# Second-stage grouped convolution as a two-output three-tap filter over 64x64 blocks

**Profiler page.** How to read it: one execution, slowest core, us unless ns; L and a number is a source line. 1 busy time by engine, 2 the same in 40 slices (tenths; PEclk the granted TensorE clock), 3 DMA queues, 4 the chain that set the end, 5 groups by cost and what they waited for, 6 DMA issues and landing times.

```text
span 548.2 us, 13985 instructions
## 1 busy us (share of the span) xinstructions
PE 533.6 (97%) x5717; PEld 457.7 (83%) x5717; DVE 250.8 (46%) x461; ACT 123.1 (22%) x289; POOL 155.4 (28%) x79
## 2 busy tenths in 40 slices
PE   5899999999999999999999999999999999999997
PEld 4677887878877989898898988989989889898896
DVE  4478888787756543423323234232342322423321
ACT  5633443443443411110101101011011010110110
POOL 0039757667666581010110101101011010110100
PEclk9999999999999999999999999999999999999999
DMA  8795556555776173031230411403213022140101
GB/s 316 266 358 199 169 200 206 183 192 189 177 262 162 51 225 113 9 121 48 74 116 3 120 73 47 120 14 106 89 31 120 38 81 95 25 120 39 39 39 38
DMA packets 38776, 66.80 MB, mean 122 GB/s; under 512 B 4384, under 2 KB 25056, under 8 KB 38752
## 3 DMA queue, kind: packets, MB, share of 16 engines
q1 hardware_dynamic: 38528, 66.09, 37.2%
q10 hardware_dynamic: 224, 0.36, 0.3%
HBM read 49.64 MB, written 16.79 MB: 121 GB/s over the span
## 4 chain that ended last, share of the span: by engine, by line
PE 96%; DVE 1%; ACT 1%; issue 1%; DMA 0%; DVEq 0%; ACTq 0%
PE bank L587 53%; PE bank L491 22%; PE bank L566 8%; PE bank L626 4%; PE bank L425 4%; PE bank L438 2%; PE bank L467 2%; DVE parts L915 1%; DMA cst<-in_consts 0%; PE bank L448 0%; PE bank L455 0%; PE bank L619 0%; PE bank L473 0%; DVE y_t L908 0%; DVE y_t L886 0%
## 5 line engine op out<-in xcount | busy, mean ns | idle before, releaser
L587 PE MATMUL bank<-early,parts 128*128 128x320 f32 (+1 forms) x1152 | 206.6, 337 | 0.0
L587 PEld LDWEIGHTS bank<-early,parts 128*128 128x128 f32 x1152 | 184.6, 188 | 16.6
L491 PE MATMUL bank<-late,parts 128*128 128x512 f32 x512 | 128.7, 403 | 1.5 <-ACT parts L728 1.5
L1113 POOL TENSOR_TENSOR work<-work,bias_bc 128x1024 f32<-128x1024 f32 x16 | 38.0, 2377 | 274.9 <-DMA work<-x_scratch 274.9
L491 PEld LDWEIGHTS bank<-late,parts 128*128 128x128 f32 x512 | 93.3, 190 | 22.0 <-ACT parts L728 1.7
L587 PE MATMUL bank<-late,parts 128*128 128x512 f32 x384 | 94.1, 394 | 0.0
L587 PEld LDWEIGHTS bank<-late,parts 128*128 128x128 f32 x384 | 70.9, 188 | 16.0
L728 ACT ACTIVATE parts<-y_t 128x512 fp32r<-128x512 f32 x64 | 39.7, 633 | 104.0 <-DVE y_t L998 72.7
L915 DVE TENSOR_TENSOR parts<-y_t,parts 128x512 fp32r<-128x512 f32 x64 | 56.3, 881 | 12.4 <-ACT parts L728 11.0
L1069 POOL TENSOR_TENSOR work<-work 128x512 f32<-128x512 f32 x32 | 46.8, 1464 | 45.7 <-DVE work L923 44.5
L1019 DVE TENSOR_TENSOR qk<-bank,qk 128x256 f32<-128x256 f32 x16 | 6.8, 425 | 102.1 <-ACT qk L813 102.1
(11 more groups left out here) (91 smaller groups left out, 346.1 us busy)
## 6 DMA issues: line engine op xcount, KB each, us to landing
xs<-in_x SPq DMA_DIRECT2D x16, 512.0 KB, 3.5
work<-in_x SPq DMA_DIRECT2D x16, 512.0 KB, 3.3
x_scratch<-work SPq DMA_DIRECT2D x16, 512.0 KB, 3.1
raw<-x_scratch SPq DMA_DIRECT2D x128, 64.0 KB, 3.0
work<-x_scratch SPq DMA_DIRECT2D x16, 512.0 KB, 3.7
out_tokens<-work SPq DMA_DIRECT2D x15, 512.0 KB, 2.7
stage<-in_wearly SPq DMA_DIRECT2D x8, 576.0 KB, 4.3
row_bc<-token_rows_scratch SPq DMA_DIRECT2D x30, 64.0 KB, 3.2
```

Source lines behind the costliest of these rows:

```text
L491: last = mm(bank[4 + h][:, :], parts[:, p, a, c, :], signs[:, c, h * HALF:(h + 1) * HALF], start=(k % 16 == 0), stop=(k % 16 == 15))
L587: return mm(dst, parts[:, p, a, c, :], w(b, c), start=(k == 0), stop=(close and k == 23))
L1113: g.tensor_tensor(resid[:, p, :], resid[:, p, :], bias_bc[:, :], ALU.add).then_inc(resid_ready, 1)
```

**Starting point.**

| | before |
| --- | --- |
| time, median of 3 runs | 550.84 us (550.22 to 552.04) |
| profiled execution | 550.01 us, span 548.2 us |
| TensorE matmul (PE) busy | 533.6 us, 97% |
| VectorE (DVE) busy | 250.8 us, 46% |
| GpSimd (POOL) busy | 155.4 us, 28% |
| ScalarE (ACT) busy | 123.1 us, 22% |
| convolution, share of the chain that ended last | 8% |

**Task.**

```python
def _L1_cond_ref(x, c, weight, c_weight, bias):
    # x (32, 64, 1024), weight (64, 16, 9), 4 groups, padding 4
    out = lax.conv_general_dilated(x, weight, window_strides=(1,), padding=[(4, 4)],
              dimension_numbers=('NCH', 'OIH', 'NCH'), feature_group_count=4)
    ctx = jnp.einsum('nd,od->no', c, c_weight)
    return out + ctx[:, :, None] + bias[None, :, None]

x = x + _L0_ffn_ref(_L0_cond_ref(x, ...), ...)
x = x + _L1_ffn_ref(_L1_cond_ref(x, cond_128, ...), ...)   # 1024x1024 product, query/key gate, rank-16 experts
```

**Change tried.** The rows are cut in half-blocks of four positions. With x0 to x3 four half-blocks that follow one another and B0, B1, B2 the 64x64 blocks of the filter, the two outputs y0 = B0 x0 + B1 x1 + B2 x2 and y1 = B0 x1 + B1 x2 + B2 x3 are made from four products: m1 = B0 (x0 - x2), m2 = (B0+B1+B2)/2 (x1+x2), m3 = (B0-B1+B2)/2 (x2-x1), m4 = B2 (x1-x3); y0 = m1 + m2 + m3, y1 = m2 - m3 - m4. The sums and differences of the inputs are made by GpSimd, those of the first two tiles by VectorE. A second copy of the input with the halves of the partitions exchanged (`raw_turned`) is loaded for them, by 8 more DMAs per tile. The blocks are combined once, in place, by VectorE in the first stage. VectorE adds the four products and the context in five operations instead of four. The convolution's inputs are in the place of `xs` and of `mix_w` and `weighted`, which only the first stage uses.

```diff
-        band = sb("band", [P, 2 * GROUPS, P])
+        band = sb("band", [P, 4, GROUPS, S])
+        raw_turned = sb("raw_turned", [P, 2, NBG, P])
+        steps_in = xs[:, 1, :].rearrange("p (n q) -> p n q", n=NBG)
+        pairs_in = mixes[:, :, :, :].rearrange("p a s k -> p (a s k)").rearrange("p (n q) -> p n q", n=NBG)
 ...
-            load_raw(0, 0)
+            load_raw(0, 0, False)
             replace_x1(late_i, 0)
             next_chunk(late_i)
+            load_raw(0, 0, True)
             replace_x1(late_i, 1)
 ...
-                    load_raw(i + 1, p)
+                    load_raw(i + 1, p, False)
+                    load_raw(i + 1, p, True)
 ...
-                pe.wait_ge(raw_loaded[p], (i + 1) * (16 * L8))
+                pe.wait_ge(conv_in_ready, 6 * i + 3 * p + 3)
-            def product_conv(p, other):
-                low, high = slice(0, S), slice(S, P)
-                steps = ((low, 1, slice(0, P)), (high, 0, slice(0, P)), (low, 0, low), (high, 1, high))
-                for n in range(NBG):
-                    for k, (rows, s, cols) in enumerate(steps):
-                        into = (bank[n // 4], bank[other + n // 4])[k % 2]
-                        at = (n % 4) * P
-                        for g in range(2):
-                            last = mm(into[g * S:(g + 1) * S, at + cols.start:at + cols.stop],
-                                      raw[rows, p, n, s + g * S:s + (g + 1) * S],
-                                      band[rows, s * GROUPS + n % 4, cols], start=(k < 2), stop=(k >= 2))
-                        if n % 4 == 3 and k >= 2:
-                            last.then_inc(conv_done, 1)
+            def product_conv(other):
+                into = ((bank[0], bank[1]), (bank[other], bank[other + 1]))
+                for n in range(NBG):
+                    for a, src in enumerate((steps_in, pairs_in)):
+                        for r in range(2):
+                            rows = slice(r * S, (r + 1) * S)
+                            for g in range(2):
+                                last = mm(into[a][r][g * S:(g + 1) * S, n * S:(n + 1) * S],
+                                          src[rows, n, g * S:(g + 1) * S], band[rows, a, n % 4, :], start=True, stop=True)
+                            if n == NBG - 1 and a == 1:
+                                last.then_inc(conv_done, 1)
 ...
+            def add_context(i, p, other):                       # VectorE
+                dve.wait_ge(z_lo, 4 * i + 2 * p)
+                dve.wait_ge(conv_done, 4 * i + 2 * p + 2)
+                ...
+                v.tensor_tensor(first, by_group(bank[other]), add, ALU.add).then_inc(conv_partial, 1)
+                dve.wait_ge(conv_partial, steps + 1)
+                v.tensor_tensor(second, first, by_group(bank[1]), ALU.subtract).then_inc(conv_partial, 1)
+                v.tensor_tensor(first, by_group(bank[0]), first, ALU.add).then_inc(conv_partial, 1)
+                dve.wait_ge(conv_partial, steps + 3)
+                v.tensor_tensor(first, by_group(bank[other + 1]), first, ALU.add).then_inc(z_biased, 1)
+                v.tensor_tensor(second, second, by_group(bank[other + 1]), ALU.subtract).then_inc(z_biased, 1)
+            def conv_inputs(p):                                 # VectorE, first two tiles
+                low, high = slice(0, S), slice(S, P)
+                v.tensor_tensor(steps_in, raw[:, p, :, 0:P], raw[:, p, :, 1:NB], ALU.subtract).then_inc(conv_in_ready, 1)
+                v.tensor_tensor(pairs_in[low], raw[low, p, :, 1:NB], raw_turned[low, p], ALU.add).then_inc(conv_in_ready, 1)
+                v.tensor_tensor(pairs_in[high], raw_turned[high, p], raw[high, p, :, 0:P], ALU.subtract).then_inc(conv_in_ready, 1)
 ...
             def period0(...):                                   # VectorE, first stage
                 scale_out(*before, 1)
                 split_routing(*one)
+                if conv:
+                    dve.wait_ge(raw_loaded[0], 32 * L8)
+                    ...
+                    conv_inputs(0)
                 scale_out(i, p, 0)
 ...
             scale_out(last, 1, 0)
+            dve.wait_ge(raw_loaded[1], 32 * L8)
+            conv_inputs(1)
             scale_out(last, 1, 1)
 ...
                 if ni is not None:
-                    add_context(ni, q, 4 + 2 * q, (0,))
+                    add_context(ni, q, 4 + 2 * q)
                 dve.wait_ge(wh_hi, t1)
                 v.tensor_tensor(wh_t[:, 1, :], ...)
                 if ni is not None:
-                    take_rest(ni, q, z_t, z_hi, z_lo, by_token, (0,))
-                    add_context(ni, q, 4 + 2 * q, (1,))
-                    take_rest(ni, q, z_t, z_hi, z_lo, by_token, (1,))
+                    take_rest(ni, q, z_t, z_hi, z_lo, by_block, (0,))
+                    take_rest(ni, q, z_t, z_hi, z_lo, by_block, (1,))
 ...
+            def conv_inputs(i, p):                              # GpSimd, the other tiles
+                pool.wait_ge(conv_done, 4 * i + 2 * p)
+                pool.wait_ge(raw_loaded[p], (i + 1) * (32 * L8))
+                ...                                             # the same three operations, each behind the one before
             with pool.Fori(0, PAIRS - 1) as i:
                 for p in range(2):
                     add_bias1(i, p)
+                    conv_inputs(i + 1, p)
```

More of the change, by code:

```diff
@@ L94, in adaln_ffn_kernel @@
         raw = sb("raw", [P, 2, NBG, NB])
-        mix_w = sb("mix_w", [P, S, K8])
-        weighted = sb("weighted", [P, S, K8])
+        raw_turned = sb("raw_turned", [P, 2, NBG, P])
+        mixes = sb("mixes", [P, 2, S, K8])
         agg = sb("agg", [P, 2, S])
@@ L115, in adaln_ffn_kernel @@
         wlate_s = late[:, :].rearrange("p (a c n) -> p a c n", a=2, c=L8)
+        mix_w, weighted = mixes[:, 0, :, :], mixes[:, 1, :, :]
         z_t = y_t[:, 0, :, :]
+        steps_in = xs[:, 1, :].rearrange("p (n q) -> p n q", n=NBG)
+        pairs_in = mixes[:, :, :, :].rearrange("p a s k -> p (a s k)").rearrange("p (n q) -> p n q", n=NBG)
         os_sb = work[:, 0, :]
@@ L119, in adaln_ffn_kernel @@
         sign_src = [stage[:, 0, 0:H], stage[:, 1, 0:H], late_raw[:, 0, :], late_raw[:, 1, :], os_sb,
-                    band[:, :, :].rearrange("p a n -> p (a n)"), resid[:, 0, :], resid[:, 1, :]]
+                    band[:, :, :, :].rearrange("p a g n -> p (a g n)"), resid[:, 0, :], resid[:, 1, :]]
         att_tiles = wh[0:B, :].rearrange("b (t k) -> b t k", t=TILES)
@@ L191, in adaln_ffn_kernel @@
         conv_done = sem("conv_done")
-        conv_halved = sem("conv_halved")
+        conv_partial = sem("conv_partial")
+        conv_in_ready = sem("conv_in_ready")
+        band_made = sem("band_made")
         z_biased = sem("z_biased")
@@ L282, in _ @@
                 sp.dma_start(late_raw[:, k, :], late_pairs[k]).then_inc(late_loaded[k], 16)
-            sp.dma_start(band[:, :, :].rearrange("p a n -> p (a n)"), toep).then_inc(band_loaded, 16)
+            sp.dma_start(band[:, :, :, :].rearrange("p a g n -> p (a g n)"), toep).then_inc(band_loaded, 16)
             def store_x1(i, p):
@@ L308, in _, with load_raw @@
             late_i, last = PAIRS - 3, PAIRS - 1
-            def load_raw(i, p):
+            def load_raw(i, p, turned):
                 sp.wait_ge(x1_stored[p], 16 * (i + 1))
@@ L315, in load_raw @@
                     for l in range(half):
-                        part = (lo * half + l) * CG
+                        part = slice((lo * half + l) * CG, (lo * half + l + 1) * CG)
                         at = 1 - lo
-                        sp.dma_start(raw[part:part + CG, p, :, at:at + P],
-                                     src[(1 - lo) * half + l]).then_inc(raw_loaded[p], 16)
+                        if turned:
+                            dst, l_in = raw_turned[part, p, :, :], lo * half + l
+                        else:
+                            dst, l_in = raw[part, p, :, at:at + P], (1 - lo) * half + l
+                        sp.dma_start(dst, src[l_in]).then_inc(raw_loaded[p], 16)
             load_next(last, 1, 4 * late_i + 8)
             sp.wait_ge(pads_zeroed, 2)
-            load_raw(0, 0)
+            load_raw(0, 0, False)
             replace_x1(late_i, 0)
             next_chunk(late_i)
+            load_raw(0, 0, True)
             replace_x1(late_i, 1)
@@ L332, in _ @@
             sp.dma_start(xs[:, 0, :], late_pairs[3]).then_inc(late_loaded[3], 16)
+            load_raw(0, 1, False)
             for p in range(2):
@@ L339, in _ @@
             next_chunk(last - 1)
-            load_raw(0, 1)
+            load_raw(0, 1, True)
             replace_x1(last - 1, 1)
@@ L576, in _ @@
                     pe.wait_ge(y_biased, 2 * TILES)
-                    pe.wait_ge(band_loaded, 16)
-                    pe.wait_ge(pads_zeroed, 2)
+                    pe.wait_ge(band_made, 5)
                     pe.wait_ge(u_ready, 2 * TILES)
                     inputs_of_conv(0, 0)
```

(56 more changed lines are left out.)

**Outcome.**

| | before | after |
| --- | --- | --- |
| time, median of 20 runs | 550.70 us (549.90 to 553.68) | 549.52 us (544.49 to 556.20) |
| profiled execution, span | 550.01, 548.2 us | 548.20, 546.4 us |
| PE busy | 533.6 us | 524.1 us |
| DVE busy | 250.8 us | 312.3 us |
| POOL busy | 155.4 us | 254.9 us |

The kernel is faster by about half a per cent; the forecast was 543.3 us. Before, 16 of the 20 runs lie within 1.5 us of each other; after, they spread over 11.7 us. That is a finding of its own.

The account below looks back on a forecast made before the run. TensorE was taken to bound the second stage (chain of waits 96% PE). 550.8 - 11 (convolution) + 3.5 (1 for GpSimd, 2.5 for turn and band) = 543.3 us, range 538 to 549.5, chance of faster 0.84.

Parts of the forecast that it names:

- That a 64x64 product of 64 columns costs as the first stage's mixing product does: Second stage's convolution: 64 records in 1.16 us there, so 2.15 instead of 2.84 us; 0.7 us a tile, 11 us gained.
- That GpSimd's three operations and VectorE's two remainders hold one another but end before the next tile starts: Second stage: remainders held from 316.4 to about 321.5 us, next products at 322.58, now 0.7 earlier; fits nearly always.
- That the doubled loads and the fifth addition have room: Second stage, beside PE: sixteen loads take SyncE about 7.7 us to issue instead of 3.87; the addition from PSUM has room.
- That the turn of the stages and the band's combination cost 2.5 us together: First stage and turn: VectorE's six operations for two tiles' inputs and the band's five small ones cost about 2.5 us.
- That only 1 us was to be charged to GpSimd: Second stage: GpSimd's three new operations of some 2.4 us holding VectorE's remainders, charged 1 us in all.
- That the clock would stay at full speed: Whole kernel: the prediction's sum has no term for TensorE's clock.

**Why the prediction missed: the loop was right, what stands around it was not.**

The main cause of the measured outcome: the convolution became 0.82 us shorter in the loop, 13 us over sixteen tiles, and 12 us of that was lost around the loop: about 9 in four waits of TensorE that each occur once, and about 3 in falls of its clock. With the operations behind these waits left out the kernel took 537.53 us; with them 549.52 us, and 546.2 us in those of its runs in which the clock did not fall. The forecast was 543.3 us in a range of 538 to 549.5, and the result lies just outside it.

- **That a 64x64 product of 64 columns costs as the first stage's mixing product does** was right and a little cautious: 0.7 us a tile forecast, 0.82 measured (2.84 to 2.02). A period of the second stage fell from 22.53 us to 21.72.
- **That GpSimd's three operations and VectorE's two remainders hold one another but end before the next tile starts** was right. The remainders span 4.63 us instead of some 1.3 and end 1.5 us before the products that read them. With GpSimd's operations cut to one column in 128 the period stayed at 21.71 us.
- **That the doubled loads and the fifth addition have room** was right in the loop: both were in the kernel that took 537.53 us, and sixteen loads were issued in 7.75 us (310.87 to 318.62), as forecast.
- **That the turn of the stages and the band's combination cost 2.5 us together** is the step that failed, a mis-sized term. In the two traces the band alone cost 2.45 us (the lag goes from 0.21 to 2.66). At the turn 2.23 us went ahead of the first convolution (2.66 to 4.89), 1.55 in it by a fall of the clock (3.57 us instead of 2.02) and 2.17 up to the second (5.62 to 7.79), 5.95 us; together 8.4, of which 6.85 without the fall. Put back alone into the kernel that took 537.53 us without either, the band's operations gave 540.27 us and the turn's 541.78, 7.0 us together (on a chip where the kernel before took 0.6 us less). VectorE had time to spare only between the operations that TensorE waits for: its scaling frees a bank of TensorE's, and anything put ahead of it goes straight to the end. Next to GpSimd the work was also longer than its size, 3.3 to 3.7 us for what takes 1.2.
- **That only 1 us was to be charged to GpSimd** is a second mis-sized term, and it left out the first pass of GpSimd's chain. Already in the kernel before, the third tile's loads begin 18.6 us ahead of its convolution (198.44 to 217.07), where the loop has 25.2 (304.50 to 329.70). After, its sixteen loads are issued from 207.4 to 216.3 us, GpSimd starts at 218.2 and TensorE waits 2.29 us. This wait stays, at 2.80 us, when VectorE's work at the turn is left out, so it is not the turn's delay passed on. By the medians GpSimd's inputs cost more than their wait, about 5 us: the turn's and the band's operations put back alone account for 7.0 of the 12 us.
- **Where TensorE waits for the inputs** was overlooked. In the second and the third tile the wait stands 12 products, 1.96 us, ahead of the convolution. By the rows (inputs ready at 200.28 and 224.59 us, the convolutions due at about 200.4 and 224.3 without the waits) a wait directly ahead of the convolution would leave nothing of the one of 1.86 us and about 0.3 of the one of 2.29. That is an estimate; no run moved the wait.
- **That the clock would stay at full speed** was taken for granted, a term put at nothing. The kernel before gives no reason to doubt it there. In the profiled execution the first convolution took 3.57 us instead of 2.02. In an execution of the kernel without GpSimd's sums and differences the band's wait of 1.71 us was followed by a fall that cost 3.05 us. The runs spread from 544.5 to 556.2 us, those of the kernel before from 549.9 to 553.7. Leaving out VectorE's work at the turn, 5.95 us in the trace, moved the median by only 2.2 us; the mean clock was still below 0.999 in 11 of 12 runs. All six falls in the traces stand behind a wait of TensorE, which makes the waits their likely cause; no run tested a wait of another length at the same place.

The waits in the profiled execution and its clock account for that execution, 548.20 us. Where the further falls of the clock in the slower runs lie stays open: no traces of those runs exist. They came more often with GpSimd's inputs in the kernel (with the band's operations and these inputs the clock stayed up in 1 of 12 runs, with the band's alone in 4 of 5), behind the third tile's wait or in the loop, and that wait was never put back alone.

**What to carry to other kernels.**

A gain in a loop is read from the loop's period, and it was there in full; what a change moves out of the loop (preparing weights once, the first tiles, the first pass of a new chain of loads and an engine) has to be put on the timeline of the place where it lands, against the operation that TensorE waits for next, and not against the engine's busy share. A wait is also worth placing: directly ahead of the first instruction that needs it, and not further up (estimated here, not tried). Work handed to an engine with slack is free only behind the operations that others wait for. And here new waits of 1.5 to 2 us in a TensorE otherwise busy came with a second cost in some executions, a fall of its clock, which shows as scatter between runs: a spread that grows with a change is a reason to look for single waits.

**What the runs showed of the hardware.**

- The granted clock fell to its lower level (1.2 GHz for 2.4; 0.50 of full speed from 57.5 to 60 us in one trace; the first convolution took 3.57 us for 2.02) behind waits of 1.55, 1.71, 1.92, 1.93 and twice 1.95 us, and stayed up behind waits of 1.48, 1.72, 1.83, 1.86, 2.29 and 2.80 us. The band's wait of 1.7 us had no fall behind it in three executions and one of 3.05 us in a fourth; the turn's of 1.92 to 1.95 us had one in all four traces that have this wait. The Trainium skill says that TensorE's clock is set by how busy it was recently and that the number of slow products at a kernel's start varies from run to run ("TensorE: Matmul & The Clock Gate", Part 1: The HAM clock gate); these traces, with falls in mid-kernel, fit the first and show a like variation, none or 3.05 us for the same wait.
- VectorE's operation with two SBUF inputs took 1.21 us where GpSimd's next one began only 0.87 us behind its start (175.17 and 176.04), and 3.31 and 3.72 us where GpSimd's had begun first; where the two alternate, each waits for the other, and GpSimd's own took 3.37 us instead of 2.4. VectorE's operations with one input in PSUM (128x512) took 0.67 to 0.69 us throughout. The Trainium skill describes this as an exclusive lock on a shared pair of SBUF ports, held for the whole instruction, by whichever comes first ("SBUF — State Buffer", Who interferes with whom); these durations agree.
- 64 block products of 64 columns in four 64x64 quarters of the array took 2.02 us where 64 of which half had 128 columns took 2.84: the time went down by 29%, the columns by a third.
